# Correction terms for the DFT and rotary tables, loaded and added on the chip

**Profile.** The page is one execution under the profiler, slowest core; times in us unless marked ns, Lnnn a source line. Parts: engine busy times, 40 slices in busy tenths (PEclk is TensorE's granted clock), DMA queues, the critical chain, the costliest instruction groups (busy, mean ns, idle before and its releaser), DMA issues.

```text
span 1526.7 us, 14951 instructions; the slowest of 8 cores (1513.4 to 1526.7 us)
## 1 busy us (share of the span) xinstructions
PE 1064.2 (70%) x4388; PEld 352.6 (23%) x4388; DVE 568.5 (37%) x717; ACT 626.3 (41%) x737; POOL 141.9 (9%) x559
## 2 busy tenths in 40 slices
PE   0089996345556557777877778877778787787763
PEld 0034442112222212222222122322222222222221
DVE  0012113433335334443543444452444352444341
ACT  0000000110101038886238788236887434878531
POOL 0000000100001000000240000141000033000033
PEclk9999998687778879999889999788999988999976
DMA  7870000232223640000230000222000022000012
GB/s 112 120 132 0 1 0 0 56 76 56 56 69 69 107 93 1 1 1 1 56 97 15 1 1 1 45 56 65 1 1 0 18 66 83 1 1 1 1 45 66
DMA packets 83807, 59.97 MB, mean 39 GB/s; under 512 B 69138, under 2 KB 69394, under 8 KB 83730
## 3 DMA queue, kind: packets, MB, share of 16 engines
q1 hardware_dynamic: 72786, 33.58, 9.8%
q0 software_dynamic: 10944, 25.43, 8.7%
HBM read 50.87 MB, written 8.39 MB: 39 GB/s over the span
## 4 chain that ended last, share of the span: by engine, by line
PE 39%; ACT 21%; DMA 15%; DVE 10%; issue 9%; POOL 4%; ACTq 0%; POOLq 0%; DVEq 0%; SPq 0%
ACT PT L495 17%; PE psA L175 11%; PE psB L515 4%; PE psA L515 4%; PE psA L486 3%; PE psB L486 3%; DMA xs<-x 3%; DMA h2TgT<-hs 2%; PE psB L517 2%; PE psA L517 2%; DMA U<-rop 2%; DVE bst L208 2%; PE psB L619 1%; DMA U<-cp 1%; DMA W<-wqpt 1%
## 5 line engine op out<-in xcount | busy, mean ns | idle before, releaser
L495 ACT ACTIVATE PT<-psA 128x1024 bf16<-128x1024 f32 x256 | 251.4, 1022 | 117.4 <-PE psA L488 116.2
L495 ACT ACTIVATE PT<-psB 128x1024 bf16<-128x1024 f32 x256 | 250.1, 1021 | 57.9 <-PE psB L488 57.9
L175 PE MATMUL psA<-U 128*128 128x512 bf16 x768 | 168.6, 383 | 85.4 <-DMA U<-wit 81.3
L230 ACT ACTIVATE stt<-stt,epsb 128x1 f32<-128x1 f32 x64 | 18.8, 294 | 394.6 <-POOL stt L227 387.8
L515 PE MATMUL psA<-PT,U 128*65 128x512 bf16 x256 | 99.5, 389 | 68.5 <-ACT PT L495 68.4
L515 PE MATMUL psB<-PT,U 128*65 128x512 bf16 x256 | 100.2, 391 | 65.7 <-ACT PT L495 64.5
L215 POOL TENSOR_TENSOR stt<-agA,agB 128x1 f32<-128x1 f32 x64 | 12.2, 190 | 1144.1 <-DVE agB L213 1143.9
L175 PEld LDWEIGHTS psA<-U 128*128 128x128 bf16 x768 | 75.5, 99 | 178.0 <-issue 89.5
L230 ACT ACT_TABLE_LOAD x1 | 1.3, 1283 | 275.3 <-POOL stt L225 275.3
L486 PE MATMUL psA<-qTg,U 64*128 64x512 bf16 x256 | 99.0, 397 | 13.0 <-DMA qTg<-rop 13.0
L437 DVE RECIPROCAL recl<-psB 1x512 bf16<-1x512 f32 x14 | 46.9, 3351 | 152.6 <-PE psB L517 152.6
(11 more groups left out here) (133 smaller groups left out, 1359.3 us busy)
## 6 DMA issues: line engine op xcount, KB each, us to landing
xs<-x SPq DMA_DIRECT2D x32, 512.0 KB
out<-x1g POOLq DMA_DIRECT2D x16, 512.0 KB, 3.4
U<-cp POOLq DMA_DIRECT2D x1, 2048.0 KB, 18.7
U<-sp POOLq DMA_DIRECT2D x1, 2048.0 KB, 17.5
U<-wrt POOLq DMA_DIRECT2D x1, 2048.0 KB, 17.3
U<-wit POOLq DMA_DIRECT2D x1, 2048.0 KB, 16.2
W<-wkpt POOLq DMA_DIRECT2D x1, 2048.0 KB, 15.5
W<-wvt POOLq DMA_DIRECT2D x1, 2048.0 KB, 14.6
```

The costliest lines, as they stand in the source:

```text
L175: e.matmul(o, l, r, start=st, stop=sp)),
L230: op("scalar", lambda e: e.activation(s_[:, 5:6], s_[:, 4:5], AF.Ln, bias=epsb[:], scale=0.5), waits=(e6, ev_eps), inc=sS)
L495: e.activation(o, i, AF.Exp, scale=0.125)), waits=tuple(we), inc=sS)
```

**Starting point.**

| | before |
|---|---|
| time, median of 2 runs | 1529.71 us (1526.92 to 1532.5) |
| profiled execution, time | 1528.25 us |
| profiled execution, span of the slowest core | 1526.7 us |
| spans of the 8 cores | 1513.4 to 1526.7 us |
| PE / ACT / DVE / POOL busy | 1064.2 / 626.3 / 568.5 / 141.9 us |
| share of DMA in the chain that ended last | 15% |
| first matmul | 81.3 us |

**Reference program.**

```python
x = x + layernorm(attention(layernorm(x)))      # 16 heads of 64, rotary embedding on q and k
x = x + layernorm(ffn(layernorm(x)))
# ffn:
w = complex(w_freq_real, w_freq_imag)
y = real(ifft(einsum('bnd,do->bno', fft(x), w))) + bias
```

**Patch.** The host computes the cosine and sine matrices in float64 and hands over, beside their float32 values, the float32 of what is left (`cpl`, `spl`). For the rotary tables it hands over two more tables (`cosl`, `sinl`), which are all zeros. The kernel loads the four extra arrays into buffers not yet in use (`PT`, `Msb`) and adds them to the bf16 tables. `spl` goes into the same half of the buffer as `cpl`. Some explicit waits of loads on the one before are dropped; the wait that `op` adds stays.

```diff
     op("gpsimd", lambda e: e.dma_start(out=cosb[:], in_=cosT_h[:]), inc=sG, inc_by=16)
-    op("gpsimd", lambda e: e.dma_start(out=sinb[:], in_=sinT_h[:]), waits=(ev(sG),), inc=sG, inc_by=16)
+    op("gpsimd", lambda e: e.dma_start(out=sinb[:], in_=sinT_h[:]), inc=sG, inc_by=16)
+    op("gpsimd", lambda e: e.dma_start(out=PT[:, 0:512], in_=cosl_h[:]), inc=sG, inc_by=16)
+    op("gpsimd", lambda e: e.dma_start(out=PT[:, 512:1024], in_=sinl_h[:]), inc=sG, inc_by=16)
+    ev_ropel = ev(sG)
+    op("vector", lambda e: e.tensor_tensor(cosb[:], cosb[:], PT[:, 0:512], ALU.add), waits=(ev_ropel,), inc=sV)
+    ev_cadd = ev(sV)
+    op("vector", lambda e: e.tensor_tensor(sinb[:], sinb[:], PT[:, 512:1024], ALU.add), inc=sV)
+    ev_sadd = ev(sV)
...
-    op("gpsimd", wload(U0[:, 0:8192], cp_h), waits=(ev(sG),), inc=sG, inc_by=16);     ev_cp = ev(sG)
-    op("gpsimd", wload(U0[:, 8192:16384], sp_h), waits=(ev_cp,), inc=sG, inc_by=16); ev_sp = ev(sG)
+    op("gpsimd", wload(U0[:, 0:8192], cp_h), inc=sG, inc_by=16);     ev_cp = ev(sG)
+    op("gpsimd", wload(U0[:, 8192:16384], sp_h), inc=sG, inc_by=16); ev_sp = ev(sG)
+    op("gpsimd", wload(Msb[:, 0:8192], cpl_h), inc=sG, inc_by=16); ev_cpl = ev(sG)
+    op("vector", lambda e: e.tensor_tensor(U0[:, 0:8192], U0[:, 0:8192], Msb[:, 0:8192], ALU.add),
+       waits=(ev_cp, ev_cpl), inc=sV)
+    ev_cpadd = ev(sV)
+    op("gpsimd", wload(Msb[:, 0:8192], spl_h), waits=(ev_cpadd,), inc=sG, inc_by=16); ev_spl = ev(sG)
+    op("vector", lambda e: e.tensor_tensor(U0[:, 8192:16384], U0[:, 8192:16384], Msb[:, 0:8192], ALU.add),
+       waits=(ev_sp, ev_spl), inc=sV)
+    ev_spadd = ev(sV)
     op("gpsimd", wload(U1[:, 0:8192], wrt_h), waits=(ev_sp,), inc=sG, inc_by=16);    ev_wr = ev(sG)
     op("gpsimd", wload(U1[:, 8192:16384], wit_h), waits=(ev_wr,), inc=sG, inc_by=16); ev_wi = ev(sG)
...
-    phase0_product(Bi_v, [(WrT_v, Sp_v), (WiT_v, Cp_v)], (ev_cp, ev_sp, ev_wr, ev_wi))
+    phase0_product(Bi_v, [(WrT_v, Sp_v), (WiT_v, Cp_v)], (ev_cpadd, ev_spadd, ev_wr, ev_wi))
...
-        wl = [ev_kproj] + ([ev_kT[g - 2]] if g >= 2 else [])
+        wl = [ev_kproj] + ([ev_kT[g - 2]] if g >= 2 else ([ev_cadd, ev_sadd] if g == 0 else []))
```

More of the change, by code:

```diff
@@ L22, in host_constants @@
     ang = 2.0 * np.pi * np.outer(j, j) / D
-    Cp = (np.cos(ang) / 32.0).astype(np.float32)
-    Sp = (np.sin(ang) / 32.0).astype(np.float32)
+    C64 = np.cos(ang) / 32.0
+    S64 = np.sin(ang) / 32.0
+    Cp = C64.astype(np.float32); Sp = S64.astype(np.float32)
+    Cpl = (C64 - Cp).astype(np.float32); Spl = (S64 - Sp).astype(np.float32)
     inv = 1.0 / 10000.0 ** (np.arange(0, DH, 2, dtype=np.float32) / DH)
@@ L27, in host_constants @@
     cosT = np.cos(freqs); sinT = np.sin(freqs)
-    cosTt = np.ascontiguousarray(cosT.reshape(NT, 128, 32).transpose(1, 0, 2).reshape(128, NT * 32))
-    sinTt = np.ascontiguousarray(sinT.reshape(NT, 128, 32).transpose(1, 0, 2).reshape(128, NT * 32))
+    cosL = np.zeros_like(cosT); sinL = np.zeros_like(sinT)
+    tile = lambda a: np.ascontiguousarray(a.reshape(NT, 128, 32).transpose(1, 0, 2).reshape(128, NT * 32))
     ones128 = np.ones((1, 128), dtype=bfd)
     ident64 = np.eye(64, dtype=bfd)
-    return Cp, Sp, cosTt, sinTt, ones128, ident64
+    return Cp, Sp, Cpl, Spl, tile(cosT), tile(sinT), tile(cosL), tile(sinL), ones128, ident64
 def perm_f_of_pos():
@@ L48, in build @@
     cp_h  = H("cp", [D, D]);   sp_h = H("sp", [D, D])
+    cpl_h = H("cpl", [D, D]);  spl_h = H("spl", [D, D])
+    cosl_h = H("cosl", [128, NT * 32]); sinl_h = H("sinl", [128, NT * 32])
     wrt_h = H("wrt", [D, D]);  wit_h = H("wit", [D, D])
@@ L705, in make_inmaps @@
 def make_inmaps(ins):
-    Cp, Sp, cosTt, sinTt, ones128, ident64 = host_constants()
+    Cp, Sp, Cpl, Spl, cosTt, sinTt, cosL, sinL, ones128, ident64 = host_constants()
     f = perm_f_of_pos()
@@ L712, in make_inmaps @@
         wot=np.ascontiguousarray(ins["L0_attn_Wo"].T),
-        cp=Cp, sp=Sp,
+        cp=Cp, sp=Sp, cpl=Cpl, spl=Spl, cosl=cosL, sinl=sinL,
         wrt=np.ascontiguousarray(ins["L0_ffn_w_freq_real"].T),
```

**Predicted.** The prediction took a serial chain of loads on GpSimd's queue to bound the first 81 us; small tables 8.7, correction matrices 36 and an addition 6.8 us sum to 51 us, so 1529.7 + 51 = about 1580 us, range 1571 to 1590.

**Effect.** The edit cost 2.7% of the run time.

| | before | after |
|---|---|---|
| time, median | 1530.17 us (10 runs) | 1571.9 us (11 runs) |
| ratio, 95% interval | | 1.0272 (1.0241 to 1.0304) |
| profiled execution, time | 1528.25 us | 1573.97 us |
| first matmul, mean of the 8 cores | 77.1 us | 117.5 us |
| from there to the core's end, mean | 1443.3 us | 1444.7 us |

What follows compares the result with a forecast made beforehand.

Steps and rivals of the forecast that it cites:

- Nothing behind absorbs the delay: After the first matmul: VectorE's queue otherwise empty, key and value weights still early, so the rest merely shifts: 1529.7 + 51.
- a better granted clock later: TensorE, 400 to 800 us: clock 1.00 instead of 0.87 saves some 36 us, about 1544 us; little weight, within 2%: 0.04.
- Dropping the explicit waits removes nothing: GpSimd's load queue: the recording helper makes each load wait for the one before anyway, so dropping explicit waits gains nothing.
- two small tables: Load chain before the first matmul: two small table loads at 4.4 us each add 8.7 us.
- two correction matrices: Load chain before the first matmul: two correction matrix loads at 18 us each add 36 us.
- addition and wait for it: GpSimd's queue stands while VectorE adds 128x8192 elements, as the second correction reuses the buffer: 16 x 0.425 = 6.8 us.
- a few us: Load chain: loads landing a little faster or slower than their neighbours move the sum by this much.

**Why the prediction was right, and what its sum got wrong.**

The forecast was 1580 us (1571 to 1590), by 51 us of added work in the serial chain of loads ahead of the first matmul, and that everything behind would shift. The time was 1571.9 us: inside the range, 0.9 us above its lower end. The mechanism was right; that the range held is partly luck, as all errors of the sum went the same way.

**The main cause holds.** The kernel is 41.6 us (36.9 to 46.5) slower because the first matmul comes 40.3 us later (117.5 instead of 77.1 us, mean of the cores), held back by two 2 MB loads, an addition and two small loads put ahead of the weight loads in a queue in which each load waits for the one before to land. With the same four loads moved behind the value weights, and the additions left out, the first matmul came at 75.1 us and the kernel took 1.0023 times (1.0006 to 1.0041) the time of the one before. With no added loads and the first load merely held back until the first matmul was 51.4 us late, it took 47.3 us more (41.8 to 52.9). The bytes cost close to nothing; their place does.

**Nothing behind absorbs the delay.** From the first matmul to a core's end it took 1443.3 us before and 1444.7 us after (mean of the cores). The way that the prediction named for an end on the other side, a better granted clock later, did not occur. The median of the cores of each die, before and then after:

```profile
die 0 (median of its cores): 1522.6 us, clock 0.893
die 1 (median of its cores): 1518.5 us, clock 0.895
```

```profile
die 0 (median of its cores): 1562.7 us, clock 0.895
die 1 (median of its cores): 1561.9 us, clock 0.897
```

**Dropping the explicit waits removes nothing**, as predicted: after the change every load on the queue still starts half a microsecond or more after the one before has landed.

**The sum was 11 us too large**, and each term was mis-sized in the same direction:

| term | predicted | measured, as steps of the first matmul |
|---|---|---|
| two small tables | 8.7 us | 4.3 us: 77.1 to 81.4 with the tables alone |
| two correction matrices | 36 us | 30.9 us: 81.4 to 112.3 with the matrices too, the second in a buffer of its own, so that no load ahead of the first matmul waits for an addition |
| addition and wait for it | 6.8 us | 5.2 us: 112.3 to 117.5 in the changed kernel |
| sum | 51.5 us | 40.4 us |

Two kernels that are the same up to the first matmul differed by 2 us in it (77.1 us before, 75.1 us with the loads moved behind), so each step holds to about that. The prediction allowed loads that differ from their neighbours "a few us"; it came to 11.

The step that failed for the matrices is "2 x 18 = 36 us", read from two neighbours in the chain. It took the pace of a load for a constant, and took it on the slowest core, whose loads were among the longest (its first matmul came at 81.3 us, the mean of the cores was 77.1 us). But the pace goes by the place in the chain: before the change the four loads took 18.1, 16.4, 15.7 and 14.8 us on average; after it the six took 16.7, 16.1, 15.2, 14.4, 14.6 and 14.8 us. The added loads stand third and fourth and took 15.2 and 14.4 us, and pushed the weight loads to places where they too are short. The warning stood in the page of the profile before: the six loads listed there took 18.7, 17.5, 17.3, 16.2, 15.5 and 14.6 us, in their order.

For the small tables, the step "2 x 4.4 us" was right for the start of the matrix loads (7.7 us later with the tables alone) but wrong for their end, since the loads behind ran shorter and gave 3.4 us back.

For the addition, scaling 0.425 us for 512 elements by 16 carried the fixed part of a short instruction along; 8192 elements took 4.43 us, and with a buffer of its own the second correction's load started 4.6 us sooner after the first. The Trainium skill, "VectorE: DVE Perf Modes", section "Mode 2×_1P — pack two bf16 into one 32-bit read", gives two results per cycle for such an addition; at the 0.96 GHz of its specifications I estimate 4.27 us from that page, and the trace's 4.43 us agrees but for 0.16 us, the fixed part that 512 and 8192 elements give together.

**Why the loads get shorter.** It is not the time since the start: with the chain merely delayed, the four loads, from 61.5 us on, again started long and got shorter: 17.2, 16.7, 16.1 and 15.1 us. The traces point to the neighbour core. The two cores of a pair (0 and 1, 2 and 3, and so on) begin their first 2 MB load within 1.6 us of each other, drift to 5 to 9 us, and the wider the distance, the shorter the loads: 17.3 us below 0.5 us of distance, 14.7 us above 5 us. While cores 2 and 3 both moved data (33 to 42 us, before the change) they wrote 144 and 152 GB/s; with core 2 between two loads, core 3 wrote 213 GB/s. At half a load's distance one core's pause falls into the other's transfer. At the third place of the chain the correlation of distance and duration was -0.89 within the pairs and between -0.38 and 0.04 for other pairings of the cores. This is read from the traces and was not forced in a run; why the first load took between 16.4 and 18.1 us from trace to trace stays open. The Trainium skill, "HBM Reference", section "Specifications (TRN2)", says that the two cores of a pair share the bandwidth of their HBM, about 425 GB/s for a core alone and 358 GB/s each with both streaming. The loads read float32 and write bf16, so reads are twice the writes (8.91 MB more read for 4.46 MB more written by the queue); 213 GB/s written are 426 GB/s read, which agrees, while 144 and 152 are 288 and 304 GB/s, below the page's share; for these loads the measured figures hold.

**What to carry to other kernels.**

Before adding a load, ask which wait ends last in the stretch where it lands: in a serial chain in front of the first matmul it costs up to its whole length (the two matrices 30.9 us, the two small tables 4.3 of 8.7 us, because the loads behind them ran shorter), and behind the last load that the matmul needs the same bytes cost close to nothing (here 3.5 us, 0.9 to 6.3). When pricing a repeated transfer, read its duration place by place and on several cores, not from one neighbour on the slowest core; here the trend within six equal loads was worth about a fifth of the first. An instruction on 16 times the elements can cost less than 16 times as much: here it was 10.4 times.

**What the runs showed of the hardware that was not expected.**

Equal loads of 2 MB on GpSimd's queues took from 18.7 down to 13.4 us in one execution, without any change of the program, and settled near 14.5 to 15 us on average. In each pair one core went ahead, now the even one and now the odd one (before, cores 1, 3, 4 and 7 reached the first matmul first in their pairs, after, cores 0, 2, 4 and 6), so that the first matmul spread by 9 to 10 us over the cores in these two traces.

Three fills of 128x16640 bf16 elements on VectorE, put in to delay the first load, took 13.9 us each, but 49 us from the first's start to the last's end: about 3.5 us stand before each, with the engine waiting for nothing that the profile shows, and 3.4 us stood before the one fill of the kernel before as well. A group of VectorE in the kernel before:

```profile
L273 DVE MEMSET U<- 128x16640 bf16 x1 | 13.9, 13925 | 3.4 <-issue 3.4
```

That is why the delay came out at 52.7 us instead of the 41 us that were meant.
